# A decoder layer on one core: the prologue in another order, and three scans of batch 1 put into stage 0

## The chip, the core and the metric

The kernel runs on one core of a Trainium2 chip. The core has TensorE (PE in the profile; PEld is its weight load), VectorE (DVE), ScalarE (ACT), GpSimd (POOL) and SyncE (SP), which here issues nearly all of the DMAs. Each engine works through its own list of instructions in order, and waits at an instruction until the semaphores named there have their values. The metric is the device time of one execution in microseconds; lower is better. TensorE's granted clock has two levels, 1.2 and 2.4 GHz, which the profile shows as 0.50 and 1.00.

## What is computed

One decoder layer on x (4 batches, 512 tokens, 256 features): gated linear attention with 16 heads, cross attention to a context of 512 tokens, and a feed-forward network, each followed by a residual sum and a layer norm. Cut to what matters here:

```python
q, k, v = heads(x @ Wq), heads(x @ Wk * SCALE), heads(x @ Wv)        # 8, 8 and 16 wide
decay   = exp(log_sigmoid(x @ Wg1 @ Wg2) / 16)
state   = state * decay[..., None] + k[..., :, None] * v[..., None, :]   # a scan over 512 tokens
o       = normalised(einsum('bhd,bhde->bhe', q, state))                  # per head, mean and variance
x       = layernorm(x + (silu(x @ Wg + bg) * o) @ Wo)
Q, K, V = x @ W_q, ctx @ W_k, ctx @ W_v
x       = layernorm(x + (softmax(Q @ K.T / 4) @ V) @ W_o + b_o)
x       = layernorm(x + sigmoid(xr @ W_r) * (square(relu(xk @ W_k)) @ W_v))   # xr, xk: x mixed with its last token
```

## The kernel before

Features lie on the partitions, tokens along the free axis (tiles of 128 x 512). The work of a batch has five parts, which run one stage apart: r (projections and scans), o (gate, norm, K and Q), b (scores and values), f (feed-forward) and e (the last norm). Stage s has batch s in part b, s+1 in o and s+2 in r. A stage has 16 steps n of 4 slots i, written (n, i) below; each slot has one score tile, and tables tell what else stands in a slot on each engine. Nothing reorders this: the order of a list is the order in the code, and two engines meet through semaphores alone. The prologue does parts r and o of batch 0 and part r of batch 1, before stage 0.

In part r, each of the 16 value features e of a batch has a product with k (`W[e]`), a scan over the tokens on VectorE, and a product with q. For batch 0, TensorE picks row e of the values into a bank (`value_picked`, L823), VectorE multiplies by kT (`first_product`, L1800) and scans (`first_scan`, L1808), and GpSimd multiplies by qT (`multiply`, L1993). For batch 1, the values come from memory (`values_in`) and GpSimd does both products (L2040 and L1993). Four features are then summed by head on TensorE (`reduce_four`, L690), which gives the outputs o0 and o1.

Then come, for batch 0 in the prologue: squares (L1374), their mean by head (`first_variance`, L833), the inverse deviation, gate and scale (L1832), the output projection (gy0, gy1: `by_token`, L672), the residual (`add_half`, L1837), the statistics (L1536, L1542), x1b (L1431), its turn (`turn`, L680), Q0 and Q1 (`by_feature`, L658). K and Q are split into three bf16 parts by ScalarE and VectorE (`first_part`, `rest_of` L1517, `second_part`, `last_part` L1521), written to memory by `part_out`, and read back as KS and QS, which hold the parts several times. The first 16 row maxima (`first_max` L854, `max_tile` L1665) close the prologue with `first_parts` and `max_rows`; a score tile of a group needs the maxima of its four heads.

PSUM has eight banks, and the table `PROLOGUE` gives each tile of the prologue its bank. A tile can be written when the tile before it in that bank has been read (`free_for`). Where the reader is VectorE, it often counts the bank free by a semaphore instruction after the one that read it:

```python
def first_log(r):
    dve.wait_ge(kz_ln, count(1, r, 1))
    dve.scalar_tensor_tensor(ab[:, 0, :], bank("gg", r)[:, :], 0.0, ab[:, 0, :], ALU.min, ALU.subtract)\
       .then_inc(kz_ls, 1)
    dve.wait_ge(kz_ls, count(1, r, 1))
    dve.sem_inc(emptied("gg", r), 1)
```

In the same way `first_scan(1, 15)` counts free the bank of batch 1's decay, bank 7, which the first sum of values (`pv0`, `value_row` L733, at slot (1, 1) of stage 0) writes next.

At the start, `begin` counts up 106 semaphores to their first values, one instruction each, and every engine waits in `begun` until that is done. `keep_busy` and the first 12 matmuls have no result that is used.

## Time and profile before

| | |
|---|---|
| time, median of 3 runs | 497.14 us (496.88 to 497.94) |
| span of the profiled execution | 497.0 us |
| TensorE busy | 441.1 us, 89% |
| VectorE busy | 378.0 us, 76% |
| ScalarE busy | 286.1 us, 58% |
| GpSimd busy | 227.7 us, 46% |
| first score tile (stage 0 begins) | 93.1 us after the span's start |

The span is the time from the first to the last instruction of the profiled execution; it stands 0.1 us under the median, so a sum made on the span is carried over to the time as it is. Busy shares are averages over a prologue of 93 us, four stages of scores and a tail, and what a change in the prologue is worth is read there and in the stage behind it.

### The profile page before, as it was taken

The numbers are of one execution on the slowest core, as the hardware profiler recorded it, in microseconds if no ns is written. First come the engines' busy times: TensorE is split into PE (matmuls) and PEld (weight loads), VectorE is DVE, ScalarE is ACT, GpSimd is POOL, SyncE is SP. The second block draws the span as 40 slices with busy tenths as digits, with TensorE's granted clock in tenths as the row PEclk, the third lists the DMA queues.
The fourth block names the chain that finished last, engine by engine and source line by source line (L and its number), as shares of the span: only waits on it lengthen the run. The fifth ranks groups of instructions, "written<-read, shape, count | busy, mean of one in ns | idle before, by whom it ended". The sixth has DMA issues, their size and how long they took to land.

```text
span 497.0 us, 6253 instructions
## 1 busy us (share of the span) xinstructions
PE 441.1 (89%) x1918; PEld 186.3 (37%) x1918; DVE 378.0 (76%) x639; ACT 286.1 (58%) x512; POOL 227.7 (46%) x226
## 2 busy tenths in 40 slices
PE   8999989898988989899888998988999888888994
PEld 3433533234332214363342423543433342333563
DVE  1788988966679897577897998599858679764285
ACT  3234453454477666744877766556786635677443
POOL 5477896651168994521589775434021011020000
PEclk8999989999989989999999999999999979999998
DMA  6736636333496424024944204230243310000101
GB/s 200 271 115 167 174 115 192 84 67 76 116 246 171 121 60 115 15 70 144 241 125 114 73 2 116 76 75 2 68 103 75 76 54 2 2 0 1 44 1 44
DMA packets 26512, 47.33 MB, mean 95 GB/s; under 512 B 5456, under 2 KB 16368, under 8 KB 26480
## 3 DMA queue, kind: packets, MB, share of 16 engines
q1 hardware_dynamic: 24512, 44.05, 33.2%
q10 hardware_dynamic: 1968, 2.88, 2.3%
q8 instruction: 16, 0.26, 0.3%
q14 instruction: 16, 0.13, 0.1%
HBM read 35.19 MB, written 9.96 MB: 91 GB/s over the span
## 4 chain that ended last, share of the span: by engine, by line
PE 56%; DVE 25%; ACT 8%; issue 6%; POOL 2%; ACTq 1%; DMA 0%; DVEq 0%; POOLq 0%
PE bank L658 16%; DVE MX L1665 11%; PE bank L672 10%; PE bank L733 8%; PE bank L719 6%; PE bank L710 6%; ACT PT L1235 3%; PE bank L823 3%; PE bank L690 2%; DVE W L1563 2%; DVE W L1808 1%; DVE st L1536 1%; DVE den L1685 1%; PE bank L950 1%; POOL W L1993 1%
## 5 line engine op out<-in xcount | busy, mean ns | idle before, releaser
L1665 DVE TENSOR_REDUCE MX<-bank 128x1 f32<-128x512 f32 x256 | 166.0, 682 | 70.1 <-PE bank L710 67.0
L1235 ACT ACTIVATE PT<-bank 128x512 f32<-128x512 f32 x256 | 144.8, 597 | 89.8 <-PE bank L719 84.9
L710 PE MATMUL bank<-KS,QS 96*128 96x512 bf16 x240 | 88.6, 387 | 26.5 <-DVE MX L1665 25.2
L719 PE MATMUL bank<-QS,KS 99*128 99x512 bf16 x256 | 95.7, 387 | 9.6 <-ACT PT L1235 8.1
L733 PE MATMUL bank<-PT,Vs 128*32 128x512 f32 x512 | 70.0, 620 | 4.0 <-ACT PT L1235 4.0
L1993 POOL TENSOR_TENSOR W<-qT,W 128x512 f32<-128x512 f32 x48 | 62.2, 1300 | 23.6 <-DVE W L1563 10.7
L719 PEld LDWEIGHTS bank<-QS,KS 99*128 99x128 bf16 x256 | 24.2, 97 | 99.4 <-issue 56.3
L710 PEld LDWEIGHTS bank<-KS,QS 96*128 96x128 bf16 x240 | 23.4, 98 | 73.5 <-DVE MX L1665 47.5
L1982 POOL TENSOR_TENSOR W<-kT,W 128x512 f32<-128x512 f32 x32 | 42.6, 1331 | 6.7 <-ACT kT L1082 6.7
L1563 DVE TENSOR_TENSOR_SCAN W<-bank,W 128x512 f32<-128x512 f32 x32 | 38.8, 1213 | 0.2 <-ACT bank L1097 0.2
L1808 DVE TENSOR_TENSOR_SCAN W<-bank,W 128x512 f32<-128x512 f32 x32 | 37.9, 1208 | 0.2 <-POOL W L2040 0.2
L2027 POOL TENSOR_TENSOR MP<-MX,zero 128x16 bf16<-128x16 f32 x15 | 3.6, 240 | 56.1 <-issue 33.4
L1993 POOL TENSOR_TENSOR W<-xr,W 128x512 f32<-128x512 f32 x16 | 21.2, 1331 | 9.8 <-DVE W L1808 9.8
L1960 POOL TENSOR_TENSOR rs<-mv,eps 128x4 f32<-128x4 f32 x9 | 1.8, 202 | 50.3 <-DVE mv L1542 50.3
L733 PEld LDWEIGHTS bank<-PT,Vs 128*32 128x32 f32 x512 | 10.3, 109 | 27.8 <-issue 24.9
L1966 POOL TENSOR_TENSOR OT<-OT,den 128x512 f32<-128x512 f32 x9 | 12.3, 1363 | 17.7 <-ACT den L1267 17.7
L2040 POOL TENSOR_TENSOR W<-xr,W 128x512 f32<-128x512 f32 x16 | 20.2, 1276 | 0.1
L959 PE MATMUL bank<-identb 128*128 128x512 bf16 x70 | 18.9, 379 | 0.0
L690 PE MATMUL bank<-W,hsel 128*32 128x512 f32 x128 | 17.9, 633 | 0.8 <-POOL W L1993 0.7
L1973 POOL TENSOR_TENSOR ka<-ka 128x512 f32<-128x512 f32 x4 | 4.2, 1039 | 30.9 <-DVE ka L1636 19.1
L658 PE MATMUL bank<-x1T,xwq 128*128 128x512 f32 x32 | 16.7, 655 | 0.9 <-ACT x1T L1335 0.8
L672 PE MATMUL bank<-wo,oS 128*128 128x256 f32 x64 | 15.1, 380 | 0.4 <-DVE oS L1832 0.4
(229 smaller groups left out, 718.8 us busy)
## 6 DMA issues: line engine op xcount, KB each, us to landing
W<-v_rows SPq DMA_DIRECT2D x20, 512.0 KB, 9.3
k_parts<-parts SPq DMA_DIRECT2D x24, 128.0 KB, 2.3
KS<-k_parts SPq DMA_DIRECT2D x16, 192.0 KB, 3.5
q_parts<-parts SPq DMA_DIRECT2D x24, 128.0 KB, 2.4
QS<-q_parts SPq DMA_DIRECT2D x16, 192.0 KB, 3.5
cT<-in_cT SPq DMA_DIRECT2D x4, 512.0 KB, 4.4
xtok<-in_x SPq DMA_DIRECT2D x4, 512.0 KB, 10.4
W<-v_rows ACTq DMA_DIRECT2D x4, 512.0 KB, 5.8
```

The lines of the kernel that those rows point to most:

```text
L658: ins = pe.matmul(out, w_of(k), x_of(k), start=(k == 0), stop=(k == ND - 1))
L672: ins = pe.matmul(bank(name, b)[:, half * D:(half + 1) * D], x[:, k, tt * P:(tt + 1) * P], w[:, k, :], start=(k == 0), stop=(k == tiles - 1))
L690: ins = pe.matmul(bank(f"o{g}", a)[32 * j:32 * j + 32, :], hsel[:, i, :], W[:, 4 * q + j, :], start=(i == 0), stop=(i == 1))
L710: pe.matmul(bank(n, b)[:, :], QS[0:NS, h, i * P:(i + 1) * P], KS[0:NS, h, :], start=True, stop=True).then_inc(filled(n, b), 1)
L719: pe.matmul(bank(name, b)[:, :], KS[0:NR, h, kt * P:(kt + 1) * P], QS[0:NR, h, :], start=True, stop=True).then_inc(filled(name, b), 1)
L733: ins = pe.matmul(bank(f"pv{g}")[32 * j:32 * j + 32, :], Vs[:, kt, 4 * g + j, :], PT[:, n % 2, j, :], start=(kt == 0), stop=(kt == NT - 1))
L1235: act.activation(PT[:, n % 2, j, :], bank(name, b)[:, :], ACT.Exp).then_inc(emptied(name, b), 1)
L1563: dve.tensor_tensor_scan(W[:, e, :], bank("decay", r)[:, :], W[:, e, :], 0.0, ALU.mult, ALU.add).then_inc(s_done, 1)
L1665: dve.tensor_reduce(MX[:, NT * h + i:NT * h + i + 1], bank(n, b)[:, :], AX.X, ALU.max).then_inc(emptied(n, b), 1)
L1808: dve.tensor_tensor_scan(W[:, e, :], bank("decay", r)[:, :], W[:, e, :], 0.0, ALU.mult, ALU.add).then_inc(s_done, 1)
L1982: pool.tensor_tensor(W[:, e, :], kT[:, :], W[:, e, :], ALU.mult).then_inc(u_pool, 1)
L1993: pool.tensor_tensor(W[:, e, :], qT1 if r == 1 else qT[:, :], W[:, e, :], ALU.mult).then_inc(p_done, 1)
```

## The change

The semaphores are counted up by three engines: VectorE has 33 of them, GpSimd 43, SyncE 30. The small weights wg1T and wg2 go to ScalarE's queue, ahead of wv, so SyncE's first load is x. Nine idle matmuls stand ahead of the first weight product and three behind it. The picks v4, v12, v13 and v14 come ahead of a projection or a sum. The last product with q of batch 0 is done by VectorE. The projections of batch 1 (gg, gk, gq) come in another order and in other banks: gg and gk are both in bank 1, one behind the other, as before, but gk now second and placed between the variance and gy0; gq is behind gy1, and K0 behind that. Two of the four tiles of x1b are done by VectorE. The scans of batch 1, the remainders of K and Q and the part-writes to memory are in another order; all eight value loads of batch 1 are issued by SyncE. Nine scans come ahead of the first maxima (before: twelve), four behind (as before), and the last three stand in stage 0. Sums 2 and 3 of batch 1 and its gate move to later slots of stage 0.

```diff
+              (1, 2): ("K0", "o", 2), (1, 3): ("K1", "o", 1), (3, 0): ("var", "o", 0), (4, 1): ("gy0", "o", 2), (4, 3): ("gy1", "o", 1), ...
...
+    ("gg", 1, 1), ("o1", 0, 2), ("var", 0, 5), ("gk", 1, 1), ("gy0", 0, 4), ("gy1", 0, 3), ("gq", 1, 2), ("decay", 1, 7),
+    ("K0", 0, 0), ("gt0", 0, 5), ("gt1", 0, 1), ("Q0", 0, 6), ("K1", 0, 2), ("Q1", 0, 1), ("V0", 0, 4),
...
-EARLY_SCANS = 12
+EARLY_SCANS = 9
+
+SECOND_SCANS = {(0, 2): 13, (1, 0): 14, (1, 2): 15}
...
-MAXIMA[0] = {**dealt("b", 0, (5, 7, 8, 7, 6, 3, 5, 2, 3, 2), range(4, H)), **NEXT_MAXIMA}
+MAXIMA[0] = {**dealt("b", 0, (4, 6, 8, 8, 7, 3, 5, 2, 3, 2), range(4, H)), **NEXT_MAXIMA}
...
         def begin(engine, part, done):
 
-            for s, start in counting[part::2]:
-                engine.sem_inc(s, start)
+            for k in part:
+                for s, start in counting[k::10]:
+                    engine.sem_inc(s, start)
...
-            load(wg1T, "wg1T", wgg_in)
-            load(wg2, "wg2", wgg_in)
             sp.dma_start(xT[:, :, :], t["xT"][0]).then_inc(x0_in, 16)
+            begin(sp, range(7, 10), begun_sp)
...
-                for q in range(VQ // 2):
+                for q in range(VQ):
                     sp.wait_ge(r_done, count(RQ, 0, q // 2 + 1))
                     values_in(sp, 1, q)
...
-                if at == (2, 0):
+                if o == 1 and at in ((1, 0), (2, 0)):
+                    reduce_four(1, at[0] + 1)
+                if at == ((3, 0) if o == 1 else (2, 0)):
                     pe.wait_ge(o_sq, count(1, o, 1))
                     pe.wait_ge(*free_for("var", o))
...
-                by_feature("gk", 1, wk, 0, ka)
                 reduce_four(0, 2)
-                by_feature("gg", 1, wkg, 0, ka)
-                by_feature("gq", 1, wq, 0, ka)
                 first_variance(0)
                 reduce_four(0, 3)
+                keep_busy("gy0", 0, 3)
                 first_variance(1)
+                by_feature("gk", 1, wk, 0, ka)
                 pe.wait_ge(w2_in, W2_ALL)
-                pe.wait_ge(cT_in, count(16, 0, 16))
-                by_feature("K0", 0, xwk, 0, cT)
-                keep_busy("gy0", 0, 4)
                 pe.wait_ge(gated0, 2)
                 by_token("gy0", 0, oS, wo, 0)
                 by_token("gy1", 0, oS, wo, 1)
...
+            def last_product():
+                dve.wait_ge(s_done, count(DV, 0, DV))
+                dve.wait_ge(*read("gq", 0))
+                dve.tensor_tensor(W[:, DV - 1, :], qT[:, :], W[:, DV - 1, :], ALU.mult).then_inc(p_last0, 1)
...
+                last_product()
                 log_in_bank(0)
                 log_in_bank(1)
-                first_log(1)
                 times_sigmoid(0)
...
                 scale_half(0)
                 scale_half(1)
                 dve.wait_ge(gated0, 2)
                 dve.sem_inc(emptied("var", 0), 1)
-                rest_of("K", K_hi0, 0, 1.0, K_rest0)
-                first_scan(1, 1)
-                first_scan(1, 2)
+                first_log(1)
                 add_half(0)
...
+                        if s == 0 and (n, i) in SECOND_SCANS:
+                            first_scan(1, SECOND_SCANS[n, i])
                         for which, h, tile in MAXIMA[s].get((n, i), []):
```

Three places show what stands where now; rows carry the waits that they name, and bank numbers.

TensorE in the prologue, from batch 0's last sum (bank2<-W,hsel) to its output projection (oS and wo), before:

```order
L690 MATMUL bank2<-W,hsel 32x512 x3
L833 MATMUL bank5<-xk,mavg 128x512 [waits o_sq]
L658 MATMUL bank0<-cT,xwk 128x512 [waits bank0_free,cT_in,w2_in]
L658 MATMUL bank0<-cT,xwk 128x512
L959 MATMUL bank4<-identb 128x512 [waits idb,bank4_free]
L959 MATMUL bank4<-identb 128x512 x3
L672 MATMUL bank4<-wo,oS 128x256 [waits bank4_free,gated0]
```

and now:

```order
L699 MATMUL bank2<-W,hsel 32x512 x3
L978 MATMUL bank4<-identb 128x512 [waits idb,bank4_free]
L978 MATMUL bank4<-identb 128x512 x2
L844 MATMUL bank5<-xk,mavg 128x512 [waits o_sq]
L667 MATMUL bank1<-ka,wk 128x512 [waits bank1_free]
L667 MATMUL bank1<-ka,wk 128x512
L681 MATMUL bank4<-wo,oS 128x256 [waits bank4_free,gated0,w2_in]
```

K0 (cT and xwk) has gone behind, and gk of batch 1 (ka and wk), which waits for bank 1, stands ahead of the output projection.

VectorE at the same place and on to the first parts of K, now; bank 1 holds batch 1's gg:

```order
L1849 TENSOR_TENSOR oS<-bank5,oS 128x512
L1798 SCALAR_TENSOR_TENSOR ab<-bank1,ab 128x512 [waits gated0,kz_ln]
L1854 TENSOR_TENSOR xtok<-bank4,xtok 128x512 [waits kz_ls,xt_in,bank4_full]
...
L1900 TENSOR_SCALAR x1b<-xtok,mv0,rs0 128x256 x2
L1825 SCALAR_TENSOR_TENSOR W<-bank7,W 128x512 [waits bank7_full,u_pool]
L1825 SCALAR_TENSOR_TENSOR W<-bank7,W 128x512 [waits u_pool]
L1529 SCALAR_TENSOR_TENSOR bank0<-bank0,parts 128x512 [waits K_hi0]
L1825 SCALAR_TENSOR_TENSOR W<-bank7,W 128x512 [waits u_pool]
L1533 TENSOR_TENSOR parts<-bank0,parts 128x512 [waits K_mid0]
```

The read of gg (L1798) is now behind the scale by the inverse deviation (L1849), and K0's two remainders (L1529 and L1533, bank 0) are behind x1b and three scans (W<-bank7,W).

VectorE from batch 0's last scans of the prologue into stage 0, now (before, the same four scans and the gate's logarithm are followed by maxima alone):

```order
L1825 SCALAR_TENSOR_TENSOR W<-bank7,W 128x512 [waits u_pool] x4
L1805 SCALAR_TENSOR_TENSOR ab<-kz,ab 128x1024 [waits z_ln]
L1677 TENSOR_REDUCE MX<-bank1 128x1 [waits m_parts,bank1_full,w2_in]
L1677 TENSOR_REDUCE MX<-bank2 128x1 [waits bank2_full]
L1825 SCALAR_TENSOR_TENSOR W<-bank7,W 128x512 [waits u_pool]
L1677 TENSOR_REDUCE MX<-bank4 128x1 [waits bank4_full]
L1677 TENSOR_REDUCE MX<-bank3 128x1 [waits bank3_full]
L1825 SCALAR_TENSOR_TENSOR W<-bank7,W 128x512 [waits u_pool]
L1677 TENSOR_REDUCE MX<-bank1 128x1 [waits bank1_full]
L1677 TENSOR_REDUCE MX<-bank4 128x1 [waits bank4_full]
L1677 TENSOR_REDUCE MX<-bank3 128x1 [waits bank3_full]
L1825 SCALAR_TENSOR_TENSOR W<-bank7,W 128x512 [waits u_pool]
```

Scans 13, 14 and 15 of batch 1 stand among the first maxima of stage 0, the last of them behind seven maxima.

## Rows read from the trace of the kernel before

**Rows 1.** The page: its span, and the chain that ended last, by engine.

```profile
span 497.0 us, 6253 instructions
...
PE 56%; DVE 25%; ACT 8%; issue 6%; POOL 2%; ACTq 1%; DMA 0%; DVEq 0%; POOLq 0%
```

**Rows 2.** The chain (start us, us): VectorE's first and last pause between increments.

```profile
1.05 0.07 issue
...
5.78 0.07 issue
```

**Rows 3.** Stretches: us, busy us of PE, PEld, DVE, ACT, POOL; PE clock, DMA.

```profile
9.00:9.50 0.50, 0.50 (x2) 0.25 (x1) 0.00 (x0) 0.00 (x0) 0.50 (x1) 0.50 0.34 57
...
95.00:96.00 1.00, 0.29 (x2) 0.00 (x0) 1.00 (x2) 0.71 (x2) 1.00 (x1) 1.00 1.00 291
...
402.00:405.00 3.00, 3.00 (x12) 0.96 (x5) 2.55 (x5) 0.71 (x2) 0.00 (x0) 0.50 0.61 197
```

**Rows 4.** Timeline (start us, us, engine, line): batch 0's scans.

```profile
7.24 3.59 PE L658 MATMUL bank<-xT,wkg 128*128 128x512 f32 x4 [0.61 <-issue]
...
38.20 0.69 DVE L1800 TENSOR_TENSOR W<-bank,kT 128x512 f32<-128x512 f32 x1 [1.95 <-PE bank L823]
...
43.95 2.33 DVE L1808 TENSOR_TENSOR_SCAN W<-bank,W 128x512 f32<-128x512 f32 x2
```

**Rows 5.** Timeline, from the last scan to the output projection.

```profile
47.63 0.68 DVE L1786 SCALAR_TENSOR_TENSOR ab<-bank,ab 128x512 f32<-128x512 f32 x1
...
48.25 1.06 PE L690 MATMUL bank<-W,hsel 128*32 128x512 f32 x8 [0.31 <-POOL W L1993]
...
51.00 1.88 PE L658 MATMUL bank<-cT,xwk 128*128 128x512 f32 x4
...
54.10 3.72 PE L672 MATMUL bank<-wo,oS 128*128 128x256 f32 x16 [0.36 <-DVE oS L1832]
```

**Rows 6.** Timeline: the residual, x1b; two later norms with GpSimd's product.

```profile
58.42 0.67 DVE L1837 TENSOR_TENSOR xtok<-bank,xtok 128x512 f32<-128x512 f32 x1
...
61.10 2.07 ACT L1431 ACTIVATE x1b<-xtok,nb,rs 128x256 f32<-128x256 f32 x4 [0.24 <-DVE nb L1885]
...
137.36 1.26 POOL L1982 TENSOR_TENSOR W<-kT,W 128x512 f32<-128x512 f32 x1 [3.40 <-ACT kT L1082]
...
137.45 1.65 DVE L1549 TENSOR_SCALAR x1b<-xtok,mv,rs 128x256 f32<-128x256 f32 x2
...
139.62 0.72 DVE L1549 TENSOR_SCALAR x1b<-xtok,mv,rs 128x256 f32<-128x256 f32 x2
```

**Rows 7.** Timeline, the last part of K0 and SyncE's issues of parts.

```profile
60.21 0.66 DVE L1521 TENSOR_TENSOR parts<-bank,parts 128x512 bf16<-128x512 f32 x1
...
63.25 1.87 SPq L464 DMA_DIRECT2D KS<-k_parts  x3
...
69.29 2.61 SPq L475 DMA_DIRECT2D q_parts<-parts  x3
...
71.94 2.20 SPq L469 DMA_DIRECT2D QS<-q_parts  x3
```

**Rows 8.** Timeline of VectorE: maxima of the prologue and of stage 0.

```profile
78.38 4.88 DVE L1665 TENSOR_REDUCE MX<-bank 128x1 f32<-128x512 f32 x8 [1.36 <-PE bank L854]
...
84.08 4.88 DVE L1665 TENSOR_REDUCE MX<-bank 128x1 f32<-128x512 f32 x8 [0.83 <-PE bank L854]
...
96.00 4.86 DVE L1665 TENSOR_REDUCE MX<-bank 128x1 f32<-128x512 f32 x8
...
102.60 1.29 DVE L1665 TENSOR_REDUCE MX<-bank 128x1 f32<-128x512 f32 x2 [1.74 <-PE bank L710]
...
107.34 2.49 DVE L1665 TENSOR_REDUCE MX<-bank 128x1 f32<-128x512 f32 x4 [1.08 <-PE bank L710]
```

**Rows 9.** Timeline of TensorE: the first two sums of values.

```profile
99.24 1.07 PE L733 MATMUL bank<-PT,Vs 128*32 128x512 f32 x8
...
109.01 1.06 PE L733 MATMUL bank<-PT,Vs 128*32 128x512 f32 x8
```

More of the change, by code:

```diff
@@ L59 @@
 }
[L62 to L63 removed]
+FIRST_USES = {**{at: use for at, use in SIDE_USES.items() if use[0] not in ("K0", "K1", "gt0", "gt1", "Q0", "Q1", "var", "gy0", "gy1") and use[1] != "f"},
+              (1, 2): ("K0", "o", 2), (1, 3): ("K1", "o", 1), (3, 0): ("var", "o", 0), (4, 1): ("gy0", "o", 2), (4, 3): ("gy1", "o", 1), (6, 2): ("gt0", "o", 1), (6, 3): ("gt1", "o", 2), (7, 1): ("Q0", "o", 0), (7, 2): ("Q1", "o", 1)}
 THIRD_USES = {**{at: use for at, use in SIDE_USES.items() if use[0] not in ("gt0", "gt1", "Q0", "Q1")},
@@ L858, in prologue @@
                 pe.wait_ge(cst, 1)
-                for _ in range(12):
-                    pe.matmul(bank("gq", 0)[:, :].rearrange("p (a n) -> p a n", a=NT), MP[:, :, :].rearrange("p s n -> p (s n)"),
-                              MP[:, :, :].rearrange("p s n -> p (s n)").unsqueeze(1).broadcast_to([P, NT, P]),
-                              start=True, stop=True)
+                warm_up(9)
                 begun(pe)
@@ L925, in prologue @@
                 by_feature("Q0", 0, xwq, 0, x1T)
+                by_feature("K1", 0, xwk, 1, cT)
                 by_feature("Q1", 0, xwq, 1, x1T)
+                for n in range(NT):
+                    first_values(n)
                 by_feature("gz0", 1, wg, 0, ka)
@@ L929, in prologue @@
                 reduce_four(1, 0)
-                for n in range(NT, 2 * NT):
-                    first_values(n)
                 keep_busy("s0.0", 0, 6)
@@ L940, in prologue, with warm_up @@
                 max_rows(0, 0)
-                keep_busy("s0.0", 0, 8)
-                reduce_four(1, 2)
+                keep_busy("s0.0", 0, 10)
+            def warm_up(times):
+                for _ in range(times):
+                    pe.matmul(bank("gq", 0)[:, :].rearrange("p (a n) -> p a n", a=NT), MP[:, :, :].rearrange("p s n -> p (s n)"),
+                              MP[:, :, :].rearrange("p s n -> p (s n)").unsqueeze(1).broadcast_to([P, NT, P]),
+                              start=True, stop=True)
             def first_sums(tile):
@@ L1021, in _ @@
                                 max_tile(stage[which], h, tile)
-                        if (n, i) in ROWS and stage[ROWS[n, i][0]] is not None:
-                            max_rows(stage[ROWS[n, i][0]], ROWS[n, i][1])
+                        if (n, i) in rows_of(s) and stage[rows_of(s)[n, i][0]] is not None:
+                            max_rows(stage[rows_of(s)[n, i][0]], rows_of(s)[n, i][1])
                         if i == 1 and n >= 1 and b is not None:
@@ L1498, in _ @@
             dve.memset(x2T[:, :, 0:1], 0.0).then_inc(cst, 1)
-            begin(dve, 0, begun_dve)
+            begin(dve, range(3), begun_dve)
             begun(dve)
@@ L1902, in prologue @@
                         max_tile(0, h, i)
+                    if h == 0:
+                        rest_of("Q", Q_hi0, 1, float(HD) ** -0.5, Q_rest0)
+                    if h == 1:
+                        last_part("Q", 1, Q_mid0)
                 first_parts()
-                for e in range(EARLY_SCANS, DV):
+                for e in range(EARLY_SCANS, 13):
                     first_scan(1, e)
@@ L1943, in _ @@
             pool.memset(mhalf[:, :], -0.5).then_inc(ks_half, 1)
-            begin(pool, 1, begun_pool)
+            begin(pool, range(3, 7), begun_pool)
             begun(pool)
```

143 lines of the change are left out of this document (74 added, 69 removed), and 8 rows, old and new, of the table PROLOGUE.

## Prediction

> **What bounds the kernel now.** I read the page first: its span and the chain of work that ended last. TensorE holds 56% of that chain and VectorE 25% [rows 1]. That is a mean over stages with different limits, so I read the prologue and the beginning of stage 0 in the timeline, engine by engine, and the granted clock by stretches.
>
> The prologue is one chain. It begins with the counting up of semaphores: VectorE counts 53 of the 106, from 1.05 to 5.78 us, one each 0.09 us [rows 2]. Then comes batch 0's first projection gg, at the lower clock (0.50) [rows 3, 4]. After it VectorE sets the pace with products and scans, with three waits for picks of 3.0 us together, the longest 1.95, and ends the last scan at 46.28 (43.95 + 2.33) [rows 4]. The last product, on GpSimd, lets the last sum begin at 48.25, and the output projection stands at 54.10 to 57.82 [rows 5]. The residual, x1b and the parts of K and Q follow [rows 6, 7], then 16 maxima, 0.61 us each, until 88.96 [rows 8]. In stage 0 VectorE takes eight maxima without a pause from 96.00, and then has pauses: 1.74 us before 102.60, 1.08 before 107.34, and one like it between [rows 8]. TensorE makes the first sum of values, pv0, at 99.24 and the second at 109.01 [rows 9]. So in the prologue a microsecond on the chain counts fully, and VectorE has free time behind pv0, not ahead of it.
>
> **The start.** GpSimd now has the longest list, 43 increments. At VectorE's 0.09 us each they end 1.0 us earlier than 53 did; if GpSimd's are cheaper, the 33 of VectorE end it, 1.8 us earlier. I take -1.3, between them, since the two ends are near each other. The idle matmuls now stand on both sides of the first weight product, so TensorE is busy when gg comes: its four matmuls take 3.59 us at the lower clock [rows 4] and four of the same shape 1.88 at the full one [rows 5], so -1.7; bound 0, if the clock is not granted by then. Together the two are 3.0. Of the 3.0 us of waits for picks, the reordered v12 to v14 and v4 spare 2.1; some 0.9 stays, as three other picks still come a little late. Bounds -1.5 and -3.0. The last scan then ends at 46.28 - 1.3 - 1.7 - 2.1 = 41.2.
>
> **The last product and the gate.** GpSimd's product and its hand-over took 48.25 - 46.28 = 1.97 us. On VectorE, a product of this size is about 0.67 (as the residual sum of the same shape [rows 6]), with hand-overs 1.0: -1.0. The scale by the inverse deviation, which ended just ahead of 54.10 [rows 5], then ends at 48.0.
>
> Here the change adds a wait. gk of batch 1 needs bank 1, and the reader that frees it, `first_log(1)`, 0.68 us [rows 5], has moved behind that scale on VectorE. gk stands ahead of gy0 on TensorE. So gk begins at 48.0 + 0.7 + 0.2 = 48.9, where gy0 could have begun at 48.1, and gy0 stands 1.9 us of gk behind that. Before it TensorE has nothing but the three idle matmuls for some 4 us, and I take the lower clock for gk and gy0, as gg had it at the end of TensorE's first wait. At full clock gk, gy0 and gy1 take 1.88 + 3.72 = 5.6 us [rows 5]; with 1.7 us more for a half-clock stretch like gg's, 7.3, less 0.4 for overlap. gy1 ends at 55.8, 2.0 earlier than before.
>
> **Residual, x1b and K0.** The second residual sum begins at 56.0 (before 58.42) and x1b, 2.68 us later as before [rows 6], at 58.7. ScalarE did four tiles in 2.07. Now VectorE does two of them. A pair of such norms takes VectorE 1.65 us beside GpSimd's product and 0.72 without one [rows 6]. GpSimd multiplies without a break here, so I take 1.65, and 60.35 for the end. By the undisturbed row it would be 0.9 earlier, which is the bound. The Trainium skill, GPSIMD Engine Reference, section 1 Specifications, has GpSimd's SBUF interfaces shared with VectorE, with contention for VectorE's instructions in a 2-port mode or with two SBUF inputs; by that rule the slower row is the right one here, and the two rows agree with it.
>
> K0 now stands on TensorE behind gq, and its remainders on VectorE behind x1b and two scans. Two scans (2.33), the first remainder (0.7), a scan (1.2) and the last part (0.66 [rows 7]) make K_lo ready at 65.1; before it was 60.87 [rows 7]. This is a loss of 4.2 us. The read-back of K, KS, was issued 2.4 us behind it (63.25), three issues take 1.87 [rows 7], and they stand on SyncE ahead of the writes of Q's parts. So: 67.5, 69.35 with the KS issues, and two q writes at 0.6: the third at 70.55. Before it went at 71.3, when the last part of Q0 was done and the QS issue followed at 71.94 [rows 7]. Of the gain of the start 0.75 us is left: first maximum at 77.6 instead of 78.38. Two remainders of Q1 now stand among the 16 maxima; some of it falls into the gap of 0.83 [rows 8], 0.7 stays. The maxima end at 88.9, as before (88.96), and with the same four scans and the gate's logarithm behind them stage 0's first maximum stands at 95.95.
>
> **Stage 0.** The three scans that leave the prologue lay in VectorE's free time there, so taking them out gains nothing. In stage 0 the last of them stands behind seven maxima and frees bank 7, which pv0 writes. 7 x 0.61 + 3 x 1.16 (a scan of rows 4) = 7.75: pv0 at 103.7 instead of 99.24, +4.45. All later score tiles stand behind pv0 in TensorE's list. From pv0 to pv1 it took 9.77 us [rows 9]; of this the variance's four matmuls (1.7) go, a sum comes in (1.0), and two short waits for maxima (0.6) fall away: -1.3. Behind pv1 the variance and two more maxima add 0.65.
>
> While TensorE waits for bank 7 it stands still for some 3.9 us. A pause of 1.44 us at 95 left the clock at 1.00 [rows 3], TensorE's first wait, ahead of gg, was longer and ended at 0.50; I take the lower clock behind pv0, +1.7 (bounds 0 and 2.8).
>
> Sum from the maxima's end on: -0.05 + 4.45 - 1.3 + 0.65 + 1.7 = +5.45, carried over from a span of 497.0, 0.1 under the median: 502.5. The gate's other slots, the loads and the sums 2 and 3 of batch 1 have cover: GpSimd and ScalarE are idle there for longer than they move (they are busy 46% and 58%), and without it a sum costs its 1.06 us [rows 5].
>
> **Rivals.**
> The clock holds (slower, but less). TensorE's idle matmuls keep it up at gy0 and the short scores at pv0: two stretches of 1.7 fall away, 502.5 - 3.4 = 499.1. For it: the 1.44 us pause that cost nothing. Against: both waits here are over twice as long.
>
> The clock turns out well everywhere (faster: the other side). Its falls in later stages (three stretches; the last at 402, clock 0.50 [rows 3]) depend on how work lies, which this change shifts. If the two above do not come and these three go too, the time is 502.5 - 5 x 1.7 = 494.0; it ends faster from four of five on (495.7).
>
> The scans hide (no change). If VectorE takes the scans in its pauses (1.74 + 1.08 + 1.08 = 3.9, three scans are 3.5) and pv0 does not wait for the seventh maximum, for example because score tiles come late, 4.45 and 1.7 fall away: 496.4. Against: the eight maxima follow each other without a pause from 96.00 on [rows 8].
>
> The change doesn't do what it says: the start gives nothing, because the loads rather than the increments bound it and the clock stays low. Then 3.0 us are missing: 505.5.
>
> **How the numbers follow.** Forecast 0.49, the clock holds 0.19, faster by the clock 0.18, the scans hide 0.09, no gain at the start 0.05. About 0.2%, 1.0 us, is what a measurement of this kernel can tell from no change. Slower is the first, second and last, 0.73, less 0.02 for their lower edges; the same is 0.09 and these 0.02; faster 0.18. The forecast's own range goes from 497.8 (no fall of the clock, the undisturbed norm, less 0.45 of other bounds) to 505.5 (a fall of 2.8 us and a start that gives 1.1 of its 3.0). For 8 in 10 the range reaches down to 496.2, over the case of hidden scans, and leaves out only the clock's good luck.
>
> **What would show it.** For the start: gg's four matmuls at 1.9 us and the last scan's end at 41.2. For the gate: gk of batch 1 waiting on TensorE for VectorE's read of bank 1 at 48 to 49, and a clock of 0.50 behind it. For K0: its last part at 65 and the first maximum at 77.6. For stage 0: TensorE's longest wait ahead of pv0, ended by VectorE's scan, pv0 at 103.7, and the clock behind it. The forecast is wrong if pv0 stands near 99, if the first maxima come 3 us earlier, or if the later stages show other clocks.

## The result, and the profile after

The changed kernel takes 503.41 us, the median of four executions (502.27 to 506.64), beside 497.01 for the kernel before; the ratio is 1.0147, 95% interval 1.0097 to 1.0197. On 497 us that is +7.3 us, from +4.8 to +9.8. It is slower, as forecast (502.5), but the start gave next to nothing, and part of the way to the loss is not the one that the forecast took.

The page of the changed kernel, its span, the granted clock in 40 slices, and the chain that ended last, by engine:

```profile
span 499.8 us, 6249 instructions
...
PEclk9999899969999999999999999998999999999998
...
PE 53%; DVE 26%; ACT 8%; issue 6%; POOL 4%; DMA 1%; ACTq 1%; SPq 0%; DVEq 0%; POOLq 0%
```

GpSimd (POOL) has gone from 2% of the chain [rows 1] to 4%. Up to pv0 the chain has it at one place only, from 92.93 to 100.07 us. The timeline of the prologue and of the beginning of stage 0, all engines (start us, us, engine, line, what it writes and reads, and in brackets the idle time before it and what ended it):

```profile
7.34 3.36 PE L667 MATMUL bank<-xT,wkg 128*128 128x512 f32 x4
...
15.03 0.69 DVE L1812 TENSOR_TENSOR W<-bank,kT 128x512 f32<-128x512 f32 x1 [1.55 <-PE bank L834]
...
41.70 2.33 DVE L1825 TENSOR_TENSOR_SCAN W<-bank,W 128x512 f32<-128x512 f32 x2
...
45.26 1.06 PE L699 MATMUL bank<-W,hsel 128*32 128x512 f32 x8
...
49.51 1.29 DVE L1849 TENSOR_TENSOR oS<-bank,oS 128x512 f32<-128x512 f32 x2 [0.19 <-ACT bank L1430]
...
50.95 0.69 DVE L1798 SCALAR_TENSOR_TENSOR ab<-bank,ab 128x512 f32<-128x512 f32 x1
...
51.75 3.42 PE L667 MATMUL bank<-ka,wk 128*128 128x512 f32 x4 [3.58 <-DVEq L1801]
...
55.01 3.62 PE L681 MATMUL bank<-wo,oS 128*128 128x256 f32 x16
...
58.66 0.69 DVE L1854 TENSOR_TENSOR xtok<-bank,xtok 128x512 f32<-128x512 f32 x1 [0.25 <-PE bank L681]
...
62.08 0.72 DVE L1900 TENSOR_SCALAR x1b<-xtok,mv,rs 128x256 f32<-128x256 f32 x2
...
66.69 0.66 DVE L1533 TENSOR_TENSOR parts<-bank,parts 128x512 bf16<-128x512 f32 x1
...
69.71 1.87 SPq L473 DMA_DIRECT2D KS<-k_parts  x3
...
74.84 1.98 PE L667 MATMUL bank<-ka,wg 128*128 128x512 f32 x4 [0.80 <-DVE parts L1533]
...
79.48 2.65 DVE L1677 TENSOR_REDUCE MX<-bank 128x1 f32<-128x512 f32 x4 [0.22 <-PE bank L865]
...
85.94 4.87 DVE L1677 TENSOR_REDUCE MX<-bank 128x1 f32<-128x512 f32 x8 [0.23 <-PE bank L865]
...
96.11 1.60 DVE L1805 SCALAR_TENSOR_TENSOR ab<-kz,ab 128x1024 f32<-128x1024 f32 x1
...
100.12 1.94 PE L699 MATMUL bank<-W,hsel 128*32 128x512 f32 x8 [2.64 <-POOL W L2014]
...
104.69 1.21 DVE L1825 TENSOR_TENSOR_SCAN W<-bank,W 128x512 f32<-128x512 f32 x1
...
106.11 1.93 PE L742 MATMUL bank<-PT,Vs 128*32 128x512 f32 x8 [2.23 <-DVEq L1829]
...
116.55 1.07 PE L742 MATMUL bank<-PT,Vs 128*32 128x512 f32 x8
```

The start is where it was: gg's four matmuls take 3.36 us and the first product stands at 15.03 (gg 3.59 before [rows 4]). The last scan ends at 44.03 (41.70 + 2.33) instead of 46.28, and the last sum begins at 45.26 instead of 48.25 [rows 4, 5]. Then gk (ka, wk) waits 3.58 us for VectorE's read of bank 1 (the row at 50.95), and the output projection stands at 55.01, later than before [rows 5], although its input is ready at 50.80. The first maximum is at 79.48 instead of 78.38, pv0 at 106.11 instead of 99.24 [rows 8, 9], behind two waits of TensorE: one for GpSimd (2.64 us, ahead of a sum), one for the last scan (2.23 us, its semaphore instruction). What GpSimd does meanwhile, its timeline:

```profile
42.99 1.27 POOL L2014 TENSOR_TENSOR W<-qT,W 128x512 f32<-128x512 f32 x1 [0.45 <-DVE W L1825]
55.95 6.18 POOL L2061 TENSOR_TENSOR W<-xr,W 128x512 f32<-128x512 f32 x5 [11.69 <-ACT xr L1354]
65.75 1.26 POOL L2014 TENSOR_TENSOR W<-xr,W 128x512 f32<-128x512 f32 x1 [3.61 <-ACT xr L1354]
66.97 1.27 POOL L2061 TENSOR_TENSOR W<-xr,W 128x512 f32<-128x512 f32 x1
...
92.93 1.26 POOL L2014 TENSOR_TENSOR W<-xr,W 128x512 f32<-128x512 f32 x1 [5.06 <-DVE W L1825]
94.15 1.26 POOL L2061 TENSOR_TENSOR W<-xr,W 128x512 f32<-128x512 f32 x1
95.37 1.26 POOL L2014 TENSOR_TENSOR W<-xr,W 128x512 f32<-128x512 f32 x1
96.60 2.24 POOL L2061 TENSOR_TENSOR W<-xr,W 128x512 f32<-128x512 f32 x1
```

It stands still for 11.69 us, until ScalarE has copied gk (kT), and again for 3.61, until it has copied gq (qT). From 65.75 on it makes the products with q (L2014) and with k (L2061) in turn, two of them 2.45 us, and each scan of batch 1 needs its product with k. Counted from the first product this turn-taking begins at 50.7; in the kernel before it begins at 37.9 (53.07, first product 15.22). It is 12.9 us late, and the forecast had GpSimd "without a break". How much of this is on the path is another matter. From 45 us to pv0 no instruction of VectorE waits for GpSimd, and TensorE's matmuls do so once, for the 2.64 us ahead of the sum at 100.12. The row at 92.93 shows what that wait goes back to: GpSimd itself has waited 5.06 us for a scan that now stands behind the first maxima.

The granted clock, the changed kernel by stretches (us, busy us of PE, PEld, DVE, ACT, POOL, then PE clock and DMA):

```profile
8.00:9.00 1.00, 1.00 (x2) 0.34 (x1) 0.00 (x0) 0.00 (x0) 1.00 (x1) 1.00 0.96 369
52.00:53.00 1.00, 1.00 (x2) 0.48 (x3) 0.00 (x0) 0.00 (x0) 0.00 (x0) 0.50 0.96 229
100.00:108.00 8.00, 5.65 (x21) 0.90 (x22) 5.46 (x8) 0.60 (x1) 5.75 (x6) 0.50 0.40 100
342.00:344.00 2.00, 2.00 (x9) 1.27 (x8) 1.74 (x8) 1.22 (x3) 1.22 (x2) 0.50 0.00 0
```

The same of the kernel before, two stretches of the later stages and a longer look at the one of [rows 3]:

```profile
141.00:143.00 2.00, 2.00 (x10) 1.15 (x7) 1.14 (x2) 1.62 (x3) 0.87 (x1) 0.50 1.03 248
182.00:184.00 2.00, 2.00 (x13) 0.23 (x9) 1.20 (x3) 1.32 (x3) 1.99 (x3) 0.50 0.00 0
401.00:405.00 4.00, 4.00 (x13) 1.24 (x14) 3.55 (x8) 0.71 (x2) 0.51 (x2) 0.50 0.51 160
```

The clock fell where the forecast had it, at gk and gy0 and around pv0. In the later stages the profiled execution of before has three such stretches, the last of them from 400 to 407, that of the changed kernel one, at 342. At the forecast's 1.7 us for a fall, the last one counted twice, that is an estimated 5 us, about what lies between 7.5 us of lateness at the second sum of values (116.55 against 109.01) and 2.8 us of span at the end. Such falls come and go between executions of one kernel: 35 executions of the kernel before, taken beside e5 to e8 below, lie between 492.5 and 499.3 us, those with a mean clock of 0.988 at 492.5 to 492.9 and those with 0.971 at 499.1 to 499.3. One pair of traces cannot tell that from an effect of the change. So the ratios, over 6 to 12 executions each (four of the changed kernel), are the measure below; and from single traces only distances are compared.

### The profile page after: what moved, and what is told of

It is laid out like the page before. It is cut to its first block, busy times and chain, and to the rows that moved or that the text cites. A ratio compares the mean times of both kernels' runs of the same rounds, so it can differ in the third digit from the quotient of the medians.

```text
span 499.8 us, 6249 instructions
## 1 busy us (share of the span) xinstructions
PE 440.0 (88%) x1916; PEld 186.5 (37%) x1916; DVE 380.3 (76%) x642; ACT 284.7 (57%) x510; POOL 226.1 (45%) x225
## 4 chain that ended last, share of the span: by engine, by line
PE 53%; DVE 26%; ACT 8%; issue 6%; POOL 4%; DMA 1%; ACTq 1%; SPq 0%; DVEq 0%; POOLq 0%
PE bank L667 15%; DVE MX L1677 11%; PE bank L681 11%; PE bank L742 7%; PE bank L728 6%; PE bank L719 5%; ACT PT L1254 3%; PE bank L699 2%; DVE W L1575 2%; PE bank L834 2%; DVE W L1825 2%; POOL W L2014 2%; DVE den L1697 1%; DVE st L1548 1%; PE bank L959 1%
## 5 line engine op out<-in xcount | busy, mean ns | idle before, releaser
L742 PE MATMUL bank<-PT,Vs 128*32 128x512 f32 x512 | 69.1, 611 | 6.2 <-ACT PT L1254 4.0
L2014 POOL TENSOR_TENSOR W<-qT,W 128x512 f32<-128x512 f32 x47 | 61.9, 1319 | 20.1 <-DVE W L1575 6.9
L2003 POOL TENSOR_TENSOR W<-kT,W 128x512 f32<-128x512 f32 x32 | 41.5, 1297 | 6.9 <-ACT kT L1101 6.9
L1575 DVE TENSOR_TENSOR_SCAN W<-bank,W 128x512 f32<-128x512 f32 x32 | 38.8, 1213 | 0.3 <-ACT bank L1116 0.3
L2061 POOL TENSOR_TENSOR W<-xr,W 128x512 f32<-128x512 f32 x16 | 21.2, 1334 | 11.7 <-ACT xr L1354 11.7
L2014 POOL TENSOR_TENSOR W<-xr,W 128x512 f32<-128x512 f32 x16 | 20.2, 1270 | 10.9 <-DVE W L1825 7.3
L742 PEld LDWEIGHTS bank<-PT,Vs 128*32 128x32 f32 x512 | 10.3, 108 | 30.3 <-issue 27.4
L667 PE MATMUL bank<-cT,xwk 128*128 128x512 f32 x32 | 15.5, 608 | 0.0
L834 PE MATMUL bank<-rl,PT 128*128 128x512 f32 x32 | 15.4, 599 | 0.0
```

Source lines behind the costliest of these rows:

```text
L667: ins = pe.matmul(out, w_of(k), x_of(k), start=(k == 0), stop=(k == ND - 1))
L742: ins = pe.matmul(bank(f"pv{g}")[32 * j:32 * j + 32, :], Vs[:, kt, 4 * g + j, :], PT[:, n % 2, j, :], start=(kt == 0), stop=(kt == NT - 1))
L1575: dve.tensor_tensor_scan(W[:, e, :], bank("decay", r)[:, :], W[:, e, :], 0.0, ALU.mult, ALU.add).then_inc(s_done, 1)
L2003: pool.tensor_tensor(W[:, e, :], kT[:, :], W[:, e, :], ALU.mult).then_inc(u_pool, 1)
L2014: pool.tensor_tensor(W[:, e, :], qT1 if r == 1 else qT[:, :], W[:, e, :], ALU.mult).then_inc(p_done, 1)
```

## The experiments

One table first, since the same distances are asked of every run. The ratio is to the kernel before on the same chip, with its 95% interval. The four columns to the right are worked out from each timeline: the start of the output projection (gy0), of the first maximum, of the gate's logarithm and of pv0, each less the start of the first product, which takes out the scatter of the start. It does not take out the clock: a fall on the way shifts every column behind it. The traces of before, e6 and e12 have one between 64 and 69 us, where Q0 and Q1 take 5.37 us (before, at 65.11); those of e5, e7 and e10 have none there, and the two take 3.67. So 63.2 against 61.2 to 61.5 for the first maximum is mostly this fall, and not the edit.

| kernel | ratio | interval | first product | gy0 | first max. | gate's log. | pv0 |
|---|---|---|---|---|---|---|---|
| before | 1 | | 15.22 | 38.9 | 63.2 | 79.5 | 84.0 |
| changed | 1.0147 | 1.0097 to 1.0197 | 15.03 | 40.0 | 64.5 | 81.1 | 91.1 |
| e1, gk ahead of gg | 1.0037 | 1.0010 to 1.0064 | 14.59 | 35.9 | 59.6 | 76.2 | 86.2 |
| e2, no scans in stage 0 | 1.0153 | 1.0112 to 1.0193 | 12.17 | 40.0 | 69.1 | 86.5 | 90.7 |
| e3, both | 1.0025 | 0.9989 to 1.0061 | 12.24 | 35.9 | 64.3 | 82.7 | 86.8 |
| e4, idle matmuls in the wait | 1.0138 | 1.0098 to 1.0179 | 15.04 | 38.5 | 63.3 | 79.9 | 89.9 |
| e5, start alone | 0.9991 | 0.9957 to 1.0025 | 12.91 | 38.9 | 61.5 | 77.6 | 82.1 |
| e6, picks and last product alone | 1.0014 | 0.9980 to 1.0048 | 13.70 | 38.9 | 63.2 | 79.3 | 83.9 |
| e7, e5 and e6 and the norm | 0.9968 | 0.9931 to 1.0004 | 12.14 | 38.9 | 61.5 | 77.6 | 83.8 |
| e8, gk, gg, gq early | 1.0021 | 0.9985 to 1.0057 | 12.14 | 38.3 | 67.1 | 85.6 | 89.8 |
| e9, gk's wait in before | 1.0179 | 1.0127 to 1.0231 | 13.60 | 45.2 | 72.5 | 88.8 | 94.9 |
| e10, e7 with x1T ahead of K1 | 0.9980 | 0.9934 to 1.0027 | 12.14 | 38.9 | 61.2 | 77.3 | 81.9 |
| e11, e1 with K0 first | 1.0034 | 0.9998 to 1.0071 | 14.51 | 35.9 | 58.7 | 76.4 | 86.4 |
| e12, stage 0 alone | 1.0063 | 1.0029 to 1.0098 | 13.77 | 38.9 | 63.2 | 79.0 | 88.4 |

**Which wait costs: gk's, or the scans in stage 0.** Theory A is gk's wait and the late products of GpSimd behind it; theory B, nearer to the forecast, is the place of the work on VectorE. The first run takes gk's wait away, by letting gk and gg change places, and on ScalarE likewise the copy of gk and the first steps of the decay:

```diff
-    by_feature("gg", 1, wkg, 0, ka)
+    by_feature("gk", 1, wk, 0, ka)
     reduce_four(0, 2)
...
-    by_feature("gk", 1, wk, 0, ka)
+    by_feature("gg", 1, wkg, 0, ka)
```

> The changed kernel with gk of batch 1 where gg of batch 1 stands, and gg where gk stands, so that gk no longer waits for VectorE's read of gg in bank 1. Theory A (that wait is the main loss): the output projection begins at about 51 instead of 55.0, GpSimd's products for batch 1 begin near 45 instead of 55.95, the first maximum comes 4 us earlier than 79.5, and the time falls by 4 us, to 499.5. Theory B (the place of K0's remainders on VectorE and the scans in stage 0 set the loss): first maximum within 1 us of 79.5, pv0 near 105, time 503.

The second leaves that wait, and puts the scans back ahead of the maxima:

```diff
-EARLY_SCANS = 9
-SECOND_SCANS = {(0, 2): 13, (1, 0): 14, (1, 2): 15}
+EARLY_SCANS = 12
+SECOND_SCANS = {}
```

> The changed kernel with twelve scans ahead of the first maxima and four behind, none in stage 0, as before; gk still waits. Theory B (the scans' place sets pv0): pv0 falls from 106.1 to about 102.5, time 500. Theory A (GpSimd's products of batch 1 are late because gk is, and the scans wait for them wherever they stand): the first maximum moves from 79.5 to 82 or later, first score by as much, pv0 falls by 1 us at most, time 502 to 504.

The third does both:

> Both edits: gk ahead of gg, and no scan in stage 0. Theory A: the two together give what neither gives alone, first maximum 75.5, pv0 near 98, time 496. Theory B: as the scans' edit alone, about 500.

Theory A held in the first two; in the third the time came near (496), but not the distances. With gk first the output projection comes 4.1 us earlier from the first product, the first maximum 4.9, pv0 4.9, and the ratio falls from 1.0147 to 1.0037, some 5.5 us; this is most of the loss. Theory A has two parts, and the rows part them: 4.1 of the 4.9 us are there at gy0 already, so they are TensorE's wait with gk and the lower clock behind it, and nothing that GpSimd does. The other 0.8 is one small instruction of VectorE, `nb`, ahead of x1b: 1.00 us beside GpSimd's late products in the changed kernel, 0.16 here. With the scans back and gk still waiting nothing is won (1.0153): from the gate's logarithm to pv0 it is 4.2 us instead of 10.0, but the first maximum is 4.6 us later, because three more scans now stand ahead of it. Some 3.4 us of that are the scans themselves and 1.4 their waits for GpSimd. VectorE in that run (no scans in stage 0), ahead of its first maxima:

```profile
77.69 1.22 DVE L1825 TENSOR_TENSOR_SCAN W<-bank,W 128x512 f32<-128x512 f32 x1 [0.18 <-POOL W L2061]
80.13 1.22 DVE L1825 TENSOR_TENSOR_SCAN W<-bank,W 128x512 f32<-128x512 f32 x1 [1.22 <-POOL W L2061]
81.27 1.86 DVE L1677 TENSOR_REDUCE MX<-bank 128x1 f32<-128x512 f32 x3
```

So the scans cost either way: ahead of the maxima they make these late, behind them they make pv0 late. Both edits together gave pv0 no gain over gk alone (86.8 against 86.2), which I had not expected. GpSimd in the run with both edits shows why:

```profile
58.09 1.27 POOL L2014 TENSOR_TENSOR W<-xr,W 128x512 f32<-128x512 f32 x1 [9.50 <-ACT xr L1354]
59.33 1.27 POOL L2061 TENSOR_TENSOR W<-xr,W 128x512 f32<-128x512 f32 x1
```

It gets kT early, makes five products, and then stands still for 9.50 us until qT is there. So the turn-taking begins at 45.9 from the first product, still 8 us behind before. The next repair was to take gq forward too (in bank 3, its copy on ScalarE ahead of the decay), with no scans in stage 0:

```diff
     by_feature("gk", 1, wk, 0, ka)
     reduce_four(0, 2)
+    by_feature("gg", 1, wkg, 0, ka)
+    by_feature("gq", 1, wq, 0, ka)
     first_variance(0)
...
     by_token("gy1", 0, oS, wo, 1)
-    by_feature("gq", 1, wq, 0, ka)
```

> The changed kernel with gk, gg and gq of batch 1 all ahead of the variance (gq in bank 3), qT copied ahead of x1b, and no scan in stage 0. With gk alone repaired GpSimd stood still for 9.5 us until qT was copied, and the twelve scans made the maxima wait. If that was what was left of the loss: GpSimd without that pause, maxima without waits for it, pv0 4 us earlier than with both edits for the same start, time 493. If not: 496.

It missed. GpSimd waits all the same, now for something else:

```profile
42.28 6.19 POOL L2061 TENSOR_TENSOR W<-xr,W 128x512 f32<-128x512 f32 x5 [0.91 <-POOLq L2068]
60.37 1.27 POOL L2014 TENSOR_TENSOR W<-xr,W 128x512 f32<-128x512 f32 x1 [11.89 <-DVE W L1825]
```

The pause is ended by VectorE's first scan of batch 1, which the change has put behind x1b (before it stood in the gate, where the product behind it follows at 53.07). Against e3 the first maximum (67.1) is 2.8 us later, and not by GpSimd: 2.4 of that are there at gy0 already, and the clock fell at the output projection (5.38 us instead of 3.69), while VectorE's waits for GpSimd ahead of the maxima went from 1.4 to 0.24 us. Three things hold GpSimd back, one behind the other: kT, qT, and the first scan. Removing one or two shows the next; a run with all three removed was not made.

**The wait by itself, in the kernel before.** On VectorE the read of gg and the first scan of batch 1 go behind the scale, on ScalarE the copy of gk and the decay behind the deviation, and on GpSimd the first product for batch 1 behind the last one of batch 0:

```diff
-    by_feature("gk", 1, wk, 0, ka)
+    by_feature("gg", 1, wkg, 0, ka)
     reduce_four(0, 2)
-    by_feature("gg", 1, wkg, 0, ka)
...
     first_variance(1)
+    by_feature("gk", 1, wk, 0, ka)
```

> The kernel before with the wait of gk alone: gg of batch 1 where gk stood, gk between the second variance and K0, in bank 1 behind gg, VectorE's read of gg behind the scale by the inverse deviation, kT's copy, the decay and the first scan of batch 1 as late as that needs. Picks, last product, start, x1b, parts and stage 0 as before. Theory A (this wait and the late start of GpSimd's products are the loss): GpSimd's products of batch 1 begin 10 us later, the scans make the maxima late, time 500 to 503. If the loss needs the other edits too: below 498.

GpSimd's first product for batch 1 moves from 43.23 to 56.42 and waits 10.30 us for ScalarE's copy; gy0 comes 6.3 us later from the first product, and the ratio is 1.0179 (1.0127 to 1.0231). The wait costs at least as much in the other kernel, without any of the other edits; here K0 stands behind gk too, ahead of gy0. And again no scan ahead of the first maximum waits for GpSimd: theory A's "the scans make the maxima late" did not happen, and the wait on TensorE was enough. The first maximum is 9.3 us later, 3.0 more than gy0; most of that is `nb` (0.97 us instead of 0.17) and a clock of 0.50 over Q0 and Q1 from 71 to 77 us, against 65 to 69 before.

**The scans in stage 0 by themselves, in the kernel before** (the tables, slots and gate of stage 0 from the change, the prologue as before):

```diff
-EARLY_SCANS = 12
+EARLY_SCANS = 9
+SECOND_SCANS = {(0, 2): 13, (1, 0): 14, (1, 2): 15}
```

> The kernel before with the part of the change in stage 0 alone: nine scans ahead of the first maxima, four behind them, three in stage 0, the later slots of sums 2 and 3 and of the gate, the new deal of maxima; the prologue on all engines as before, so GpSimd's products are early. My largest term: from the gate's logarithm to pv0 10 us instead of 4.6, pv0 4.45 us later, part of it given back by pv1 (1.3), net 3 to 4 us slower if the first maximum does not move: 498 to 499. Rival: with fewer scans ahead of them the maxima start earlier, or VectorE's pauses behind pv0 take it up: 494.8 to 496.

The first maximum does not move (63.2), and from the gate's logarithm to pv0 it is 9.4 us instead of 4.6: +4.8, where the term said 4.45. TensorE there:

```profile
96.82 1.07 PE L698 MATMUL bank<-W,hsel 128*32 128x512 f32 x8 [2.63 <-POOL W L2004]
...
102.17 1.94 PE L741 MATMUL bank<-PT,Vs 128*32 128x512 f32 x8 [2.82 <-DVEq L1821]
```

The ratio, 1.0063 (1.0029 to 1.0098), is some 3.1 us, from 1.4 to 4.9: the wait is real, and whether a part of the 4.8 is given back this interval does not tell. GpSimd's products are early in this run, and TensorE waits for it ahead of the sum all the same, 2.63 us as in the changed kernel: that wait belongs to the place of the scans and of the sum, and not to gk.

**The clock in gk's wait.**

```diff
+    keep_busy("gy0", 0, 12)
     by_feature("gk", 1, wk, 0, ka)
```

> The changed kernel with twelve idle matmuls more on TensorE right ahead of the gk that waits. If the lower clock at 51 to 55 comes from that standstill and counts on the chain: granted clock 1.00 there, gk and gy0 1.7 us shorter, first maximum at 77.8, time 501.7. If the clock falls all the same or the chain runs elsewhere: first maximum 79.5, time 503.4.

TensorE in that run keeps its pace over gk, against the 3.42 us of the changed kernel:

```profile
48.01 2.75 PE L979 MATMUL bank<-identb 128*128 128x512 bf16 x12
51.76 1.98 PE L667 MATMUL bank<-ka,wk 128*128 128x512 f32 x4 [0.99 <-DVEq L1802]
53.58 3.62 PE L681 MATMUL bank<-wo,oS 128*128 128x256 f32 x16
```

gy0, the first maximum and pv0 come 1.2 to 1.4 us earlier, so the standstill's clock is on the chain, at nearly its price of 1.7. The ratio, 1.0138 against 1.0147, cannot tell that from nothing: a chance of the clock elsewhere is as large.

**The parts that were to gain.** The start alone (semaphores, loads, idle matmuls of the diff above, in the kernel before):

> The kernel before with the new start alone (semaphores counted up by three engines, small weights from ScalarE's queue, nine and three idle matmuls). My step of 3.0 us says: first product near 12.2 instead of 15.2 in every execution, time 3 us under the kernel before. Rival: TensorE's pace at the start changes from execution to execution and not with the edit, so that gg's four matmuls take either 1.9 or about 3.4 us in the profile: first product 12.2 or 14.6 to 15.2, and the median moves by less than 1.5 us.

Its ratio is 0.9991 (0.9957 to 1.0025). TensorE at the start of that run, and at Q0 and Q1:

```profile
4.94 1.08 PE L865 MATMUL bank<-PT 16*128 16x128 f32 x4
5.95 0.82 PE L945 MATMUL bank<-MP 128*128 128x512 bf16 x3
6.63 1.95 PE L659 MATMUL bank<-xT,wkg 128*128 128x512 f32 x4
...
62.80 3.67 PE L659 MATMUL bank<-x1T,xwq 128*128 128x512 f32 x8 [0.78 <-ACT x1T L1340]
```

gg at the full pace, the first product at 12.91; but with the old start it is at 13.60, 13.70 and 13.77 in three runs and 15.22 in one, and with the new one at 12.14 to 12.91 in six runs and 14.51 to 15.04 in four. The pace changes by itself, as the rival says. At the same full pace (gg in 1.95 us) gg begins at 5.85 to 6.63 us with the new start and at 7.32 to 7.49 with the old one: there the counting up by three engines does gain, 0.7 to 1.6 us at the first product. The picks (v4 ahead of gV1 too) and the last product on VectorE, alone (with ScalarE's first squares ahead of the second gate, as in the change):

```diff
     value_picked(11)
+    value_picked(12)
+    reduce_four(0, 1)
+    value_picked(13)
+    value_picked(14)
     by_feature("gz1", 0, wg, 1, xT)
-    reduce_four(0, 1)
...
+    value_picked(15)
```

> The kernel before with the picks in the new order and the last product on VectorE, nothing else. By my terms the last sum comes 3.1 us earlier (2.1 and 1.0) relative to the first product, and with nothing late behind it the first maximum and the time too: 492.5. Rival: the gain ends at K's or Q's transfers or at GpSimd's products: the output projection comes 3 us earlier, the first maximum less than 1 us, the time stays at 495.5.

They gain nothing (1.0014), and not where the rival looked for it: gy0 already stands at 38.9 as before. TensorE in that run:

```profile
41.87 1.98 PE L658 MATMUL bank<-ka,wkg 128*128 128x512 f32 x4
43.69 1.88 PE L658 MATMUL bank<-ka,wq 128*128 128x512 f32 x4
45.40 1.02 PE L833 MATMUL bank<-xk,mavg 128*128 128x512 f32 x2
46.36 1.06 PE L690 MATMUL bank<-W,hsel 128*32 128x512 f32 x8
```

The last product ends at 43.6, but gg, gq and the variance stand ahead of the last sum, without a gap. The scans' gain is worth something only if these projections leave that place; with gk first and gg behind (e1) gy0 does come 3.0 us earlier, at 35.9. What the projections feed then comes late, and in the change the one that left was gk, for which gy0 now waits. This is the trade in the change.

All of the good parts in the kernel before, and then with two copies of ScalarE earlier:

> The kernel before with the start, the picks, the last product and two tiles of x1b on VectorE; projections of batch 1, parts of K and scans stay as before. If these four are the good part of the change and the rest is its loss: first maximum 3 to 6 us earlier than 78.4 and a time of 491 to 493, below both kernels. Rival as above: 495.

> The kernel of the run with start, picks, last product and norm, with ScalarE's middle part of K1 behind its two copies of the turned x1b. In that run Q0 waited 1.81 us for these copies. Expected: that wait back to 0.8, Q0 and the first maximum 1 us earlier counted from the first product (60.5 instead of 61.5), time 493; if the first maximum is set by K's read-back or by GpSimd, nothing changes: 494.

```diff
-    second_part("K", 1, K_rest0, K_mid0)
     for m in range(ND):
         first_copy(x1T[:, m, :], f"gt{m}", 0)
+    second_part("K", 1, K_rest0, K_mid0)
```

Their ratios are 0.9968 (0.9931 to 1.0004) and 0.9980 (0.9934 to 1.0027): the lowest of all, and neither is clear of no change. In the second Q0 does come 1 us earlier, the first maximum only 0.3.

**K0's place.** In the kernel with gk first:

```diff
-    first_scan(1, 0)
-    first_scan(1, 1)
     rest_of("K", K_hi0, 0, 1.0, K_rest0)
-    first_scan(1, 2)
+    first_scan(1, 0)
     last_part("K", 0, K_mid0)
+    first_scan(1, 1)
+    first_scan(1, 2)
```

> The kernel with gk ahead of gg, and in addition K0's two remainders on VectorE ahead of the scans of batch 1 that stood between, the middle part on ScalarE ahead of qT's copy. By my term for K0 (two scans and one scan between, 3.5 us, ahead of K's last part, which sets KS and the writes of Q's parts) the last part of K0 and the first maximum come 2 us earlier counted from the first product (57.5 instead of 59.6), time 496. If GpSimd's late products decide: the first maximum moves, pv0 does not, time 497.7.

The first maximum comes 0.9 us earlier, not 2, and pv0 not at all: 1.0034 as with gk alone (1.0037). Its rival was right, and here GpSimd is on the path: TensorE waits for it in the middle of the first maxima, and VectorE then 1.28 us for TensorE:

```profile
79.33 1.07 PE L699 MATMUL bank<-W,hsel 128*32 128x512 f32 x8 [0.98 <-POOL W L2014]
```

## Why the prediction was right, and where it was wrong

The direction was right, and so were gk's wait and the wait ahead of pv0, the two that the runs show to cost. That the time came within 0.9 us of the forecast is in part luck: 2.8 of the 3.0 us of the start did not come, which by the forecast's own sum makes 505.3, and the interval (4.8 to 9.8 us) is too wide to say what made up for it. It is also far wider than the 1.0 us that the forecast thought a measurement could tell. Counted from the first product, pv0 came at 91.1 where the forecast has 91.5 (103.7 - 12.2).

**The start** was the first failed step: "so -1.7" for gg, and -1.3 for the semaphores, 3.0 together. In the profiled execution the first product came 0.2 us earlier, and over twelve executions the start alone is worth 0.4 us, between -2.1 and +1.2. The idle matmuls do keep TensorE busy from 0.99 us on, but whether it then goes at full pace at 6 us or only at 10.5 is not in their hand. In the trace of before gg was slow for another reason: TensorE had been at full pace from 3.95 us, stood still for 0.70 and 0.61 us ahead of gg, and fell to 0.50 at 7.4. The nine and three idle matmuls do take these two gaps away; in the changed kernel the full pace had not come yet. The -1.3 came only where it had (0.7 to 1.6 us, above); at the lower pace the idle matmuls themselves last until 7.5 us, and gg begins no earlier than before.

**Picks and last product**: sized right together, 2.1 and 1.0. From the first product to the scale's end it is 35.8 us against 38.8 before, 3.1 less; of it 2.1 at the last scan's end, and 0.7 from there to the last sum (1.23 us instead of 1.97). But not mine to count as theirs: alone they give nothing; it took the projections of batch 1 off that place.

**gk's wait** was right in place and size: the output projection's input is ready at 50.80, gy1 ends at 58.63, 7.8 us later as forecast (55.8 - 48.0), with the wait (3.58 us), the lower clock and gk itself ahead of gy0. What failed was to stop there: who else waits for gk. ScalarE copies it and GpSimd multiplies by it, and the forecast said of GpSimd that it "multiplies without a break here". It had breaks of 11.69 and 3.61 us. In this kernel that reader costs little, the 0.8 us of `nb` (the chain's stretch on GpSimd, 7.1 us from 92.93 on, stands in e1 just as long); what decides is the wait on TensorE that the forecast had priced, and taking it away gives back some 5.5 us of the 7.3. GpSimd's lateness is what the repairs then run into: 1.4 us of waits in e2 and e3, and the 0.98 in e11 that keeps pv0 where it was.

**x1b**: the 1.65 us for VectorE's pair was the wrong row. It took 0.72, because GpSimd had just ended its five products (62.13) and stood still. The rule of the Trainium skill, GPSIMD Engine Reference, section 1 Specifications, that the two share their SBUF interfaces, is seen elsewhere in this trace: GpSimd's product at 96.60 took 2.24 us instead of 1.26 while VectorE read two inputs for the gate's logarithm (96.11 to 97.71). The rule was in order; which work lies beside was not. A small instruction ahead of the pair (nb), while GpSimd still multiplied, took 1.00 us; in e1, where GpSimd stood still over both, it took 0.16. So from the second residual to the end of VectorE's pair it took 4.14 us, where the forecast had 4.35.

**K0, KS and the maxima**: from the scale's end to the last part 16.6 us (forecast 17.1), to the first maximum 28.7 (29.6), through the maxima 11.3 as forecast. The sizes came near, but the way to the first maximum is another one. The forecast has KS, Q's writes and QS set it. The trace has the last of these QS reads landed at 78.38, and the first score matmul at 79.06, behind a gate projection of batch 1 (74.84), a sum and idle matmuls that follow each other without a gap. The projection waited 0.80 us for the last part of K1, and e11 shows what that is worth: with K0 earlier the wait is gone, and the first maximum comes 0.9 us earlier instead of 2. Here the size was luck.

**Stage 0**: the term of 4.45 is shown by itself (4.8 in the run of stage 0 alone). In the changed kernel pv0 stands 8.5 us behind the first maximum of stage 0, not 7.75; with stage 0 alone it is 7.8 (94.35 to 102.17). TensorE's wait for GpSimd ahead of the sum is the same in both, so "the sums 2 and 3 of batch 1 have cover" holds with stage 0 alone; what differs is the sum behind it, 1.94 us at the lower clock against 1.07, and VectorE then waits 0.28 and 0.16 us for score tiles among its maxima. From pv0 to the second sum it took 10.44 us, where the forecast has 10.17 (9.77 - 1.3, and 1.7 for the clock). "Taking them out gains nothing" holds in the kernel before (first maximum 63.2 with nine scans as with twelve) and fails in the changed one, where keeping them ahead of the maxima costs 4.6.

The lateness at pv0 can be split by differences from the table, which add up by construction: the kernel before without a fall of the clock on the way (e5) 82.1; the prologue without gk's wait 1.9 less at the first maximum (e1 against e5); 0.5 more from there to the gate's logarithm and 5.4 more from that to pv0 (10.0 against 4.6); gk's wait 4.9 (changed against e1). So the wait and the scans' new place cost about as much each, and the good parts give back 1.9.

**The clock** fell at both places; 1.2 to 1.4 us of the first one was on the chain. The price of a fall was right (5.37 against 3.67 us for Q0 and Q1). But "TensorE's first wait, ahead of gg, was longer" than 1.44 us was misread: it stood still there for 0.70 and 0.61 us and the clock fell, so the length of a wait alone does not decide. And the rivals that counted later falls mixed up executions with kernels: the falls differ as much between executions of one kernel. By its own list the forecast was wrong "if the later stages show other clocks", and they did; for the same reason that sign says nothing about the change.

**The base**: I carried the sum over from a span of 497.0 as if it stood beside 497.14 of time. In the 35 executions of before listed with both, the time is some 2 us above the span. By that gap, an estimate, the profiled one took some 499 us: one of the longer executions, not the median. The sum should have been put on the median as a difference. It makes no difference to 502.5, but it hid how far a single profile can stand off.

## What to carry to other kernels

When a step is made later, follow every reader of its result on every engine, down to the first instruction of the other engine's list that needs it; a low busy share does not say that an engine can start later without cost. Then ask of an engine that is late whether anything on the chain waits for it: GpSimd was 12.9 us late here, and TensorE's own wait was most of what the move of gk cost. A gain in one chain counts only up to the next instruction that stands ahead of its consumer in program order. And where executions of one kernel differ by more than the effect, compare distances between two marks within a trace, and times only over many executions.
